# Cross-attention and gated FFN on one core: rearranged input transfers, split query projections, and bias products issued first

## The chip, the core and the metric

One core of one Trainium2 chip runs the whole layer in one launch. The metric is device time in microseconds (us). Three runs of the kernel before gave a median of 397.02 us (396.53 to 397.12). Beside them stands one profiled execution; every duration below is from that one.

## The reference

Eight batches (B) of 112 query tokens (S) and 375 context tokens, width 512; 16 query heads and 4 key/value heads (groups g) of 32 columns; so four query heads (r) share one group. The mask is boolean, one flag for each key.

```python
# _L0_xattn_ref
Q = (query @ Wq).reshape(b, q_len, G, Hpg, dh)
K = (key @ Wk).reshape(b, kv_len, G, dh)
V = (value @ Wv).reshape(b, kv_len, G, dh)
Q = Q / math.sqrt(dh)
scores = jnp.einsum('bqghd,bkgd->bghqk', Q, K)
scores = scores + m * rel[None, None, None]        # slope of the head times (key - query)
scores = jnp.where(mask[:, None, None, None, :], scores, neg)
w = jax.nn.softmax(scores, axis=-1)
out = jnp.einsum('bghqk,bkgd->bqghd', w, V)
...
return out @ Wo
# the layer; the FFN's weights are made ternary in groups of 64
x = x + _L0_xattn_ref(_layernorm(x, axis=-1), ctx_2048, ctx_2048, mask_BxS2_bf1, ...)
x = x + _L0_ffn_ref(_layernorm(x, axis=-1), L0_ffn_w_gate_up, L0_ffn_w_proj)
```

## The kernel before

Each engine has one instruction list, written out by hand, and the lists meet only through semaphores. Nothing reorders them afterwards.

**Start.** SyncE (SP) issues the loads of `wk`, the first context, x tiles 0 to 3, `wv`, x tiles 4 to 6, `wq` and the second context; ScalarE (ACT) issues the identity, the mask, `gm_sb` and the constant rows `k_rows` (four times, L323) and `q_rows` (twice, L325). TensorE (PE) does the keys of batch 0 (L717), its values (L724), turns the seven normalised x tiles of 128 tokens (L829), and then projects queries: `queries(n)` (L731) is one head r for one half of the batches (n 0 to 3 batches 0 to 3, n 4 to 7 batches 4 to 7), each into one PSUM bank of `Q_BANK`. VectorE (DVE) normalises the x tiles (L469, L475), with the power on GpSimd (POOL); ACT copies keys, values, turned tiles and queries out of PSUM (L329, L333, L347, L339).

**Scores twice.** Row scores (queries on the partitions) give DVE the row maxima (`read_max`, L488); key scores (keys on the partitions) go to ACT's exponential (L360). Both are a product of 32 rows for each group g, in f32, and a bias product of 10 or 12 rows in bf16 that adds slope, mask and, for the key scores, the negated maximum. Group g lies on partitions 32g to 32g+31. The eight banks are used as four pairs, B01, B23, B45 and B67: two groups to a pair, so a *quad* of four groups fills two pairs. The names: `row_products` L740, `row_bias` L747, `score_products` L759, `score_biases` L765. A program's f32 matmul appears twice in the trace (two passes), a bf16 one once. So a quad is four products (eight records), then four biases.

**Steps.** `step(b)`, b = 0 to 6, does the key scores of batch b in three chunks c of 125 keys, the row scores of batch b+1 for r = 1 to 3 and of b+2 for r = 0, the keys and values of b+2, the weighted values (L785) and sums (L793), and two chunks of the FFN's weight quantisation. The maxima of a batch are turned on PE (L772), copied by DVE and carried into `q_bias` by four small SP transfers (L215); `max_in` counts them, and PE waits for it ahead of `score_biases(b, 0, ...)`. The four `k_bias<-mask_less` transfers (L229) fill in the mask; PE waits for them and for L323 and L325 once (`bias_in`, `rows_in`), ahead of the first row scores. After the steps come the last batch and the FFN (L1011, L1037), which the change leaves alone.

```python
Q_BANK = (0, 1, 2, 3, 0, 1, 0, 6)
K_FIRST, V_FIRST = (6, 0), (7, 1)
...
row_products(0, 0, 0, B67)
row_products(0, 0, 1, B45)
row_biases(0, 0, B67, B45)
keys(1, K_FIRST[1])
```

## Time and profile before

| | |
|---|---|
| median of three runs | 397.02 us |
| profiled execution, time and span | 396.01 us, of which 394.2 us from first to last instruction |
| PE busy | 372.4 us (94% of the span) |
| DVE, ACT, POOL busy | 275.8, 164.2, 50.3 us |
| chain that ended last | PE 70%, issue 14%, DVE 8%, ACT 4%, DMA 3% of the span |
| from one `keys` of a step to the next | 19.95 us (63.92 to 83.87) |

The page's busy shares are of matmuls whose ends are modelled and that overlap, so PE's 94% says that it is seldom without an instruction, not how much it does. Start times in the timeline tell more: from the start of one instruction to that of the next on PE. The chain of waits follows the last instruction back to what released it.

### The profile page before, as it was taken

To read this page: it belongs to the slowest core of one execution; us is meant where nothing else is said; L and a number is where in the kernel's file an instruction comes from. 1 tells how busy PE (TensorE), PEld (TensorE's weight loads), DVE (VectorE), ACT (ScalarE), POOL (GpSimd) and SP (SyncE) were. 2 spreads that over 40 slices of the span, in tenths; PEclk is the share of its full clock that TensorE was granted. 3 is DMA by queue.
4 is the path that set the end of the run, shared out by engine and by line. 5 is a ranking of instruction groups with operands and counts; after the bars stand their busy time and mean duration, and the time that the engine had idled before them with its cause. 6 is when DMAs were issued, how large, how long until landed. Compare 5 with 4: busy or idle time off the path is not lost.

```text
span 394.2 us, 5813 instructions
## 1 busy us (share of the span) xinstructions
PE 372.4 (94%) x2286; PEld 182.8 (46%) x2304; DVE 275.8 (70%) x466; ACT 164.2 (42%) x240; POOL 50.3 (13%) x47
## 2 busy tenths in 40 slices
PE   7689999999999999999999998999999999999796
PEld 2644544545454545453434455565444444444242
DVE  0801334797979797979878487789978888889501
ACT  1041113818181818181634644356643355334100
POOL 0320010041414141414111000000000000100000
PEclk9699999999999999999999999999999999999999
DMA  8996019980202020000000000000000000000101
GB/s 214 348 172 123 0 55 227 239 172 2 80 0 80 2 73 7 3 0 2 0 2 0 2 1 3 0 2 0 2 1 0 0 2 2 0 27 27 55 27 53
DMA packets 13190, 19.77 MB, mean 50 GB/s; under 512 B 1727, under 2 KB 9279, under 8 KB 13163
## 3 DMA queue, kind: packets, MB, share of 16 engines
q1 hardware_dynamic: 9212, 12.52, 10.3%
q0 software_dynamic: 3152, 6.29, 8.7%
q10 hardware_dynamic: 799, 0.60, 0.7%
q8 instruction: 18, 0.29, 0.3%
q14 instruction: 9, 0.07, 0.1%
HBM read 23.78 MB, written 1.84 MB: 65 GB/s over the span
## 4 chain that ended last, share of the span: by engine, by line
PE 70%; issue 14%; DVE 8%; ACT 4%; DMA 3%; SPq 1%; POOLq 0%; POOL 0%; DVEq 0%; ACTq 0%
PE pair L1011 13%; PE pair L740 7%; PE pair L731 6%; PE pair L806 6%; PE pair L724 6%; PE pair L1037 5%; PE pair L785 5%; PE pair L717 5%; PE pair L793 4%; PE pair L759 4%; DMA wv_sb<-wv 3%; DVE wqo L652 2%; PE pair L800 2%; DVE row_max L488 2%; ACT e_sb L360 2%
## 5 line engine op out<-in xcount | busy, mean ns | idle before, releaser
L1011 PE MATMUL pair<-x2t,w_sb 128*128 128x384 f16 (+1 forms) x512 | 99.6, 352 | 0.0
L488 DVE TENSOR_REDUCE row_max<-pair 112x2 f32<-112x750 f32 x64 | 57.7, 934 | 40.6 <-PE pair L747 40.3
L1011 PEld LDWEIGHTS pair<-x2t,w_sb 128*128 128x128 bf16 x512 | 50.0, 98 | 47.8 <-issue 2.0
L360 ACT ACTIVATE e_sb<-pair 125x896 f32<-125x896 f32 x48 | 42.2, 917 | 17.7 <-PE pair L765 16.9
L740 PE MATMUL pair<-k_sb,q_all 32*112 32x375 f32 x256 | 36.5, 513 | 2.5 <-ACT e_sb L360 1.5
L430 ACT ACTIVATE ffn_f<-pair 128x384 f32<-128x384 f32 (+1 forms) x32 | 17.3, 539 | 32.1 <-PE pair L1011 31.8
L724 PE MATMUL pair<-wv_sb,ctx_sb 128*125 128x128 f32 x192 | 24.9, 291 | 4.3 <-DMA wv_sb<-wv 4.3
L724 PEld LDWEIGHTS pair<-wv_sb,ctx_sb 128*125 128x125 f32 x192 | 24.5, 205 | 6.2 <-DMA wv_sb<-wv 4.9
L510 DVE RECIPROCAL rec<-pair 128x448 f32<-128x448 f32 x8 | 23.6, 2950 | 3.7 <-PE pair L793 3.7
L731 PE MATMUL pair<-xo_t,wqo 128*128 128x448 f32 x64 | 25.4, 547 | 0.8 <-ACT xo_t L347 0.8
L365 ACT ACTIVATE w2abs<-w_sb 128x1024 bf16<-128x1024 bf16 x24 | 25.3, 1056 | 1.1 <-DVE w_hat L524 1.1
L806 PE MATMUL pair<-wqo,xo_t 128*128 128x512 f32 x56 | 25.5, 598 | 0.0
L371 ACT ACTIVATE w_scale<-pair 128x1024 bf16<-128x1024 f32 x24 | 24.4, 1017 | 2.4 <-PE pair L800 2.4
L759 PE MATMUL pair<-q_all,k_sb 32*125 32x448 f32 x192 | 24.8, 580 | 0.0
L740 PEld LDWEIGHTS pair<-k_sb,q_all 32*112 32x112 f32 x256 | 13.4, 170 | 23.2 <-issue 15.4
L286 POOL TENSOR_TENSOR w_hat<-w_hat,w_sb 128x1024 bf16<-128x1024 bf16 x6 | 12.7, 2122 | 85.9 <-DVE row_max L488 85.9
L717 PE MATMUL pair<-ctx_sb,wk_sb 128*128 128x375 f32 x64 | 22.3, 490 | 0.9 <-DMA ctx_sb<-ctx_t 0.9
L785 PE MATMUL pair<-e_sb,v_sb 125*32 125x448 f32 x192 | 23.0, 550 | 0.0
L793 PE MATMUL pair<-e_sb,ones 125*32 125x448 f32 x192 | 22.5, 539 | 0.0
L629 DVE TENSOR_TENSOR ffn_f<-ffn_f 128x384 f32<-128x384 f32 (+1 forms) x30 | 18.5, 618 | 0.1
L1037 PE MATMUL pair<-w_sb,e_sb 128*128 128x512 bf16 x81 | 18.5, 379 | 0.2
L376 ACT ACTIVATE xo_t<-pair 128x448 f32<-128x448 f32 x8 | 4.4, 545 | 33.7 <-PE pair L793 33.7
(96 smaller groups left out, 477.8 us busy)
## 6 DMA issues: line engine op xcount, KB each, us to landing
ctx_sb<-ctx_t SPq DMA_DIRECT2D x8, 750.0 KB, 4.5
w_sb<-w_gu POOLq DMA_DIRECT2D x4, 1024.0 KB, 11.2
w_sb<-w_proj POOLq DMA_DIRECT2D x1, 2048.0 KB, 26.5
x_sb<-x SPq DMA_DIRECT2D x7, 256.0 KB, 9.7
out<-wqo SPq DMA_DIRECT2D x7, 256.0 KB, 2.0
wqo<-wq SPq DMA_DIRECT2D x1, 1024.0 KB, 12.6
wqo<-wo SPq DMA_DIRECT2D x1, 1024.0 KB, 14.3
q_bias<-max_sb SPq DMA_DIRECT2D x32, 1.8 KB
```

What stands on the lines that cost most here:

```text
L360: act.activation(e_v[:, c, 2 * p:2 * p + 2, :], pair[at][0:KC, :, 0:RS], ACT.Exp).then_inc(exp_done, 1)
L488: dve.tensor_reduce(row_max[:, 2 * p:2 * p + 2, r], pair[at][0:S, :, 0:NKEY], AX_X, ALU.max) \
L717: last = pe.matmul(bank[at][:, 0:NKEY], wk_sb[:, c, :], ctx_sb[:, b % 2, c, :], start=(c == 0), stop=(c == KD - 1))
L724: last = pe.matmul(bank[at][0:KC, k * P:(k + 1) * P], ctx_sb[:, b % 2, c, k * KC:(k + 1) * KC], wv_sb[:, c, :], start=(c == 0), stop=(c == ...
L731: last = pe.matmul(bank[Q_BANK[n]][:, 0:HALF], wqo[:, c, r * P:(r + 1) * P], xn_t[:, c, half * HALF:(half + 1) * HALF], start=(c == 0), st ...
L740: pe.matmul(pair[at][0:S, k, 0:NKEY], q_all[strip, b, r * S:(r + 1) * S], k_sb[strip, b % 3, :], start=True, stop=False)
L759: pe.matmul(pair[at][0:KC, k, 0:RS], k_sb[strip, b % 3, c * KC:(c + 1) * KC], q_all[strip, b, :], start=True, stop=False)
L785: pe.matmul(bank[PV][to, 0:RS], v_sb[0:KC, b % 3, c, to], e_v[:, c, g, :], start=(c == 0), stop=(c == NC - 1))
L793: last = pe.matmul(bank[DEN][to, 0:RS], ones[0:KC, 0:DH], e_v[:, c, g, :], start=(c == 0), stop=(c == NC - 1))
L806: last = pe.matmul(bank[OUT_BANK[t]][:, :], o_t[:, r, t * P:(t + 1) * P], wqo[:, r, :], start=(r == 0), stop=(r == R - 1))
L1011: last = pe.matmul(bank[to][:, 0:cols], w_gu_v[:, j, c, col:col + P], x2t[:, part, c, at:at + cols], start=(c == 0 and part == 0), stop=(c ...
L1037: last = pe.matmul(bank[PROJ_BANK[t]][:, :], of(half, c)[:, i * P:(i + 1) * P], w_pr_v[:, c, :], start=(c == 0 and part == 0), stop=(c == ...
```

## The change

The loads `wk`, `wv`, `wq`, `wo` and the contexts are stored in DRAM so that each partition's part is one contiguous run (2,048 bytes for `wk` and `wv`, 8,192 for `wq` and `wo`, 6,000 for a context, where four runs of a quarter of that stood before). `wv` is issued ahead of x, and `wq` ahead of x tiles 4 to 6. ACT issues `k_rows` and `q_rows` after its first key copy. DVE does the mask first and then the x tiles in two groups. PE turns four tiles, projects queries 0 and 1, and mixes queries 2 to 5 and tiles 4 to 6 with the row scores; queries 5, 6 and 7 lie in step 0. Row scores and key scores are issued pair by pair, two biases (which open the accumulation) and then two products, and each pair raises its own semaphore at once; the wait for `max_in` stands ahead of the first pair.

```diff
-        Q_BANK = (0, 1, 2, 3, 0, 1, 0, 6)
+        Q_BANK = (0, 1, 0, 1, 4, 5, 5, 5)
...
             def load_ctx(b):
-                sp.dma_start(ctx_sb[:, b % 2, :, :], ctx_t[b].rearrange("(c p) n -> p c n", p=P)).then_inc(ctx_in[b % 2], 16)
+                sp.dma_start(ctx_sb[:, b % 2, :, :], ctx_t[b].rearrange("p (c n) -> p c n", c=KD)).then_inc(ctx_in[b % 2], 16)
...
-            sp.dma_start(wk_sb[:, :, :], wk.rearrange("(c p) n -> p c n", p=P)).then_inc(wk_in, 16)
+            sp.dma_start(wk_sb[:, :, :], wk.rearrange("p (c n) -> p c n", c=KD)).then_inc(wk_in, 16)
             load_ctx(0)
+            sp.dma_start(wv_sb[:, :, :], wv.rearrange("p (c n) -> p c n", c=KD)).then_inc(wv_in, 16)
             for t in range(4):
                 load_x(t)
-            sp.dma_start(wv_sb[:, :, :], wv.rearrange("(c p) n -> p c n", p=P)).then_inc(wv_in, 16)
+            sp.dma_start(wqo[:, :, :], wq.rearrange("p (c n) -> p c n", c=KD)).then_inc(wq_in, 16)
             for t in range(4, NT):
                 load_x(t)
-            sp.dma_start(wqo[:, :, :], wq.rearrange("(c p) n -> p c n", p=P)).then_inc(wq_in, 16)
             load_ctx(1)
...
             pool.wait_ge(wq_in, 16)
+            pool.wait_ge(x_in[NT - 1], 16)
             pool.wait_ge(ctx_in[1], 16)
...
-            for g in range(G):
-                act.dma_start(k_bias[DH * g + 1:DH * g + AROWS, :], k_rows).then_inc(rows_in, 16)
-            for s in range(2):
-                act.dma_start(q_bias[:, s, :], q_rows).then_inc(rows_in, 16)
...
-            copy_keys(0, K_FIRST[0])
-            copy_values(0, V_FIRST[0])
-            for t in range(NT):
+            def turned(t):
                 act.wait_ge(xt_done, t + 1)
                 act.activation(xn_t[:, :, t * P:(t + 1) * P], bank[4 + t % 2][:, :].rearrange("p (c n) -> p c n", c=KD),
                                ACT.Copy).then_inc(xt_copied, 1)
-            for n in range(4):
-                copy_queries(n)
+            copy_keys(0, K_FIRST[0])
+            for g in range(G):
+                act.dma_start(k_bias[DH * g + 1:DH * g + AROWS, :], k_rows).then_inc(rows_in, 16)
+            for s in range(2):
+                act.dma_start(q_bias[:, s, :], q_rows).then_inc(rows_in, 16)
+            copy_values(0, V_FIRST[0])
+            for t in range(4):
+                turned(t)
+            copy_queries(0)
+            copy_queries(1)
+            copy_queries(2)
+            turned(4)
+            turned(5)
+            copy_queries(3)
+            turned(6)
             copy_keys(1, K_FIRST[1])
             copy_values(1, V_FIRST[1])
-            for n in range(4, 2 * R):
-                copy_queries(n)
+            copy_queries(4)
...
+                if b == 0:
+                    copy_queries(6)
                 if b + 2 < B:
-                    copy_values(b + 2, 5)
+                    copy_values(b + 2, 5 if b else 4)
                 copy_means(2 * b + 1, B01)
+                if b == 0:
+                    copy_queries(7)
...
-                if t == 3:
-                    dve.wait_ge(mask_in, 16)
-                    dve.tensor_scalar(mask_less[:, :], mask_u8[:, :], -1.0, None, ALU.add).then_inc(mask_ready, 1)
+            def normalised(first, last):
+                for t in range(first, last + 3):
...
+            dve.wait_ge(mask_in, 16)
+            dve.tensor_scalar(mask_less[:, :], mask_u8[:, :], -1.0, None, ALU.add).then_inc(mask_ready, 1)
+            normalised(0, 3)
+            normalised(4, NT - 1)
...
-            maxima(0, 0, B67, B45)
-            maxima(0, 1, B23, B67)
-            maxima(0, 2, B45, B23)
-            maxima(0, 3, B67, B45)
+            for r in range(R):
+                maxima(0, r, B67, B23)
             split_max(0)
-            copy_max(0, 2)
+            copy_max(0, 5)
...
-            def row_products(b, r, p, at):
-                for k in range(2):
-                    g = 2 * p + k
-                    strip = slice(DH * g, DH * (g + 1))
-                    pe.matmul(pair[at][0:S, k, 0:NKEY], q_all[strip, b, r * S:(r + 1) * S], k_sb[strip, b % 3, :],
-                              start=True, stop=False)
...
+            def row_scores(b, r, p, at):
                 for k in range(2):
                     g = 2 * p + k
                     rows = slice(DH * g, DH * g + XROWS)
-                    last = pe.matmul(pair[at][0:S, k, 0:NKEY], q_bias[rows, b % 2, r * S:(r + 1) * S],
-                                     k_bias_v[rows, b, :], start=False, stop=True)
+                    pe.matmul(pair[at][0:S, k, 0:NKEY], q_bias[rows, b % 2, r * S:(r + 1) * S], k_bias_v[rows, b, :],
+                              start=True, stop=False)
+                for k in range(2):
+                    strip = slice(DH * (2 * p + k), DH * (2 * p + k + 1))
+                    last = pe.matmul(pair[at][0:S, k, 0:NKEY], q_all[strip, b, r * S:(r + 1) * S], k_sb[strip, b % 3, :],
+                                     start=False, stop=True)
                 last.then_inc(mx_done, 1)
 
-            def row_biases(b, r, *at):
-                for p in range(2):
-                    row_bias(b, r, p, at[p])
-
-            def score_products(b, c, p, at):
+            def key_scores(b, c, p, at):
                 for k in range(2):
                     g = 2 * p + k
-                    strip = slice(DH * g, DH * (g + 1))
-                    pe.matmul(pair[at][0:KC, k, 0:RS], k_sb[strip, b % 3, c * KC:(c + 1) * KC], q_all[strip, b, :],
+                    rows = slice(DH * g, DH * g + AROWS)
+                    pe.matmul(pair[at][0:KC, k, 0:RS], k_bias_v[rows, b, c * KC:(c + 1) * KC], q_bias[rows, b % 2, :],
...
-
-            def score_biases(b, c, *at):
-                for g in range(G):
-                    rows = slice(DH * g, DH * g + AROWS)
-                    last = pe.matmul(pair[at[g // 2]][0:KC, g % 2, 0:RS], k_bias_v[rows, b, c * KC:(c + 1) * KC],
-                                     q_bias[rows, b % 2, :], start=False, stop=True)
-                    if g % 2:
-                        last.then_inc(sc_done, 1)
+                for k in range(2):
+                    strip = slice(DH * (2 * p + k), DH * (2 * p + k + 1))
+                    last = pe.matmul(pair[at][0:KC, k, 0:RS], k_sb[strip, b % 3, c * KC:(c + 1) * KC], q_all[strip, b, :],
+                                     start=False, stop=True)
+                last.then_inc(sc_done, 1)
...
+            def first_rows(r):
+
+                pe.wait_ge(q_copied, r + 1)
+                if r:
+                    pe.wait_ge(mx_read, row_pairs(0, r - 1, 0))
+                row_scores(0, r, 0, B67)
+                if r:
+                    pe.wait_ge(mx_read, row_pairs(0, r - 1, 1))
+                row_scores(0, r, 1, B23)
+
+            for t in range(4):
+                turn(t)
             pe.wait_ge(wq_in, 16)
-            pe.wait_ge(xt_copied, NT)
-            for n in range(4):
-                queries(n)
-
+            pe.wait_ge(xt_copied, 4)
+            queries(0)
+            queries(1)
             pe.wait_ge(rows_in, 16 * (G + 2))
             pe.wait_ge(bias_in, 16 * G)
             pe.wait_ge(v_copied, 1)
-            pe.wait_ge(q_copied, 1)
-            row_products(0, 0, 0, B67)
-            row_products(0, 0, 1, B45)
-            row_biases(0, 0, B67, B45)
+            first_rows(0)
+            queries(2)
+            turn(4)
+            turn(5)
+            first_rows(1)
+            pe.wait_ge(q_copied, 2)
+            queries(3)
+            turn(6)
+            first_rows(2)
...
+            pe.wait_ge(id16_ready, 1)
+            pe.wait_ge(xt_copied, NT)
+            turn_max(0, 5)
             pe.wait_ge(k_copied, 2)
+            pe.wait_ge(v_copied, 2)
+            row_scores(1, 0, 0, B01)
+            row_scores(1, 0, 1, B23)
             queries(4)
...
-                    pe.wait_ge(q_copied, 2 * R)
-                row_products(nxt, 2, 0, B67)
+                    pe.wait_ge(max_copied, 1)
+                    queries(5)
+                row_scores(nxt, 2, 0, B67)
...
-                score_products(b, 0, 0, B23)
+                pe.wait_ge(max_in[b % 2], max_uses(b))
+                key_scores(b, 0, 0, B23)
                 pe.wait_ge(mx_read, row_pairs(nxt, 2, 1))
-                score_products(b, 0, 1, B01)
-                pe.wait_ge(max_in[b % 2], max_uses(b))
-                score_biases(b, 0, B23, B01)
-                row_products(nxt, 3, 0, B67)
-                row_bias(nxt, 3, 0, B67)
+                key_scores(b, 0, 1, B01)
+                row_scores(nxt, 3, 0, B67)
                 pe.wait_ge(exp_done, score_pairs(b, 0, 0))
...
                 if b:
                     pe.wait_ge(rec_done, b)
+                else:
+                    pe.wait_ge(q_copied, 6)
+                    queries(6)
+                    pe.wait_ge(k_copied, 3)
                 if more:
-                    values(b + 2, 5)
...
-            score_products(last, 0, 0, B23)
-            pe.wait_ge(max_copied, B)
-            score_products(last, 0, 1, B67)
             pe.wait_ge(max_in[last % 2], max_uses(last))
-            score_biases(last, 0, B23, B67)
+            key_scores(last, 0, 0, B23)
+            key_scores(last, 0, 1, B67)
...
     a = np.asarray
+
+    def by_row(w):
+
+        return w.reshape(*w.shape[:-2], KD, P, w.shape[-1]).swapaxes(-3, -2).reshape(*w.shape[:-2], P, -1)
+
     arrays = {
         "x": a(x).reshape(TOK, D),
-        "ctx_t": a(ctx_2048).transpose(0, 2, 1),
+        "ctx_t": by_row(a(ctx_2048).transpose(0, 2, 1)),
```

PE at the start, from the turned tiles (`pair<-id_sb,e_sb`) to the first row scores and the second keys (`pair<-ctx_sb,wk_sb`), before; the four tile pairs of rows ahead of it read the same.

```order
L829 MATMUL pair<-id_sb,e_sb 128x128 [waits xt_copied,xn_done]
L829 MATMUL pair<-id_sb,e_sb 128x128 x3
L731 MATMUL pair<-xo_t,wqo 128x448 [waits xt_copied,wq_in]
L731 MATMUL pair<-xo_t,wqo 128x448 x15
L740 MATMUL pair<-k_sb,q_all 112x375 [waits v_copied,q_copied,bias_in,rows_in]
L740 MATMUL pair<-k_sb,q_all 112x375 x3
L747 MATMUL pair<-k_bias,q_bias 112x375 x4
L717 MATMUL pair<-ctx_sb,wk_sb 128x375 [waits ctx_in1]
```

The same place now.

```order
L746 MATMUL pair<-xo_t,wqo 128x448 [waits xt_copied,wq_in]
L746 MATMUL pair<-xo_t,wqo 128x448 x7
L755 MATMUL pair<-k_bias,q_bias 112x375 [waits v_copied,q_copied,bias_in,rows_in]
L755 MATMUL pair<-k_bias,q_bias 112x375
L759 MATMUL pair<-k_sb,q_all 112x375 x2
L755 MATMUL pair<-k_bias,q_bias 112x375 x2
L759 MATMUL pair<-k_sb,q_all 112x375 x2
L746 MATMUL pair<-xo_t,wqo 128x448 x4
L835 MATMUL pair<-id_sb,e_sb 128x128 [waits xt_copied,xn_done]
L835 MATMUL pair<-id_sb,e_sb 128x128 x3
L835 MATMUL pair<-id_sb,e_sb 128x128 [waits xt_copied,xn_done]
```

Two queries (eight matmuls) instead of four stand ahead of the first row scores, the third query and tiles 4 and 5 behind them, and each quad alternates two biases and two products.

ACT from its first copy, before: the constant rows are issued ahead of it.

```order
L323 DMA k_bias<-k_rows 11x3000 x4
L325 DMA q_bias<-q_rows 128x448 x2
L329 ACT_TABLE_LOAD
L329 ACTIVATE k_sb<-pair 128x375 [waits kt_done]
L333 ACTIVATE v_sb<-pair 125x384 [waits v_done]
L347 ACTIVATE xo_t<-pair 128x4x128 [waits xt_done] x7
L339 ACTIVATE q_all<-pair 128x4x112 [waits q_done] x4
```

And now.

```order
L326 ACT_TABLE_LOAD
L326 ACTIVATE k_sb<-pair 128x375 [waits kt_done]
L347 DMA k_bias<-k_rows 11x3000 x4
L349 DMA q_bias<-q_rows 128x448 x2
L330 ACTIVATE v_sb<-pair 125x384 [waits v_done]
L342 ACTIVATE xo_t<-pair 128x4x128 [waits xt_done] x4
L336 ACTIVATE q_all<-pair 128x4x112 [waits q_done] x3
```

The six issues moved behind the key copy, and four tile copies instead of seven stand ahead of the first query copy.

PE in step 0, from the keys to the first key scores (`pair<-q_all,k_sb`), before.

```order
L717 MATMUL pair<-ctx_sb,wk_sb 128x375 [waits ctx_in0]
L717 MATMUL pair<-ctx_sb,wk_sb 128x375 x3
L759 MATMUL pair<-q_all,k_sb 125x448 [waits mx_read]
L759 MATMUL pair<-q_all,k_sb 125x448
L759 MATMUL pair<-q_all,k_sb 125x448 [waits mx_read]
L759 MATMUL pair<-q_all,k_sb 125x448
L765 MATMUL pair<-q_bias,k_bias 125x448 [waits max_in0]
L765 MATMUL pair<-q_bias,k_bias 125x448 x3
```

And now.

```order
L732 MATMUL pair<-ctx_sb,wk_sb 128x375 [waits ctx_in0,q_copied]
L732 MATMUL pair<-ctx_sb,wk_sb 128x375 x3
L767 MATMUL pair<-q_bias,k_bias 125x448 [waits max_in0,mx_read]
L767 MATMUL pair<-q_bias,k_bias 125x448
L771 MATMUL pair<-q_all,k_sb 125x448 x2
L767 MATMUL pair<-q_bias,k_bias 125x448 [waits mx_read]
L767 MATMUL pair<-q_bias,k_bias 125x448
L771 MATMUL pair<-q_all,k_sb 125x448 x2
```

The wait for `max_in` moved from the biases, behind four products, to the quad's first instruction.

## Rows read from the trace of the kernel before

**Rows 1.** The page: granted clock of TensorE, 40 slices of 9.86 us, tenths.
```profile
PEclk9699999999999999999999999999999999999999
```

**Rows 2.** Windows, first query to step 0's keys: length, busy by engine, clock, DMA.
```profile
24.50:63.92 39.42, 38.38 (x181) 19.27 (x181) 11.30 (x16) 6.27 (x11) 2.96 (x4) 1.00 0.46 95
```

**Rows 3.** Timeline, 0 to 37 us: start, length, instruction, [idle before it, who ended it].
```profile
2.29 1.65 ACTq L323 DMA_DIRECT2D k_bias<-k_rows  x4
3.97 0.91 ACTq L325 DMA_DIRECT2D q_bias<-q_rows  x2
6.72 2.77 PE L717 MATMUL pair<-ctx_sb,wk_sb 128*128 128x375 f32 x8 [0.93 <-DMA ctx_sb<-ctx_t]
9.53 0.48 ACT L329 ACTIVATE k_sb<-pair 128x375 f32<-128x375 f32 x1 [3.34 <-PE pair L717]
11.00 0.69 DVE L469 BATCH_NORM_STATS2 stats<-x_sb 128x6 f32<-128x512 f32 x1 [2.09 <-DMA x_sb<-x]
12.71 0.55 DVE L475 TENSOR_SCALAR e_sb<-x_sb,mv,rstd 128x512 f32<-128x512 f32 x1
13.76 5.30 PE L724 MATMUL pair<-wv_sb,ctx_sb 128*125 128x128 f32 x24 [4.27 <-DMA wv_sb<-wv]
19.54 1.09 ACT L347 ACTIVATE xo_t<-pair 128x512 f32<-128x512 f32 x2
20.28 1.11 PE L829 MATMUL pair<-id_sb,e_sb 128*128 128x128 f32 x8 [0.34 <-ACT xo_t L347]
20.94 1.09 ACT L347 ACTIVATE xo_t<-pair 128x512 f32<-128x512 f32 x2 [0.32 <-PE pair L829]
24.50 12.27 PE L731 MATMUL pair<-xo_t,wqo 128*128 128x448 f32 x32 [0.78 <-ACT xo_t L347]
```

**Rows 4.** Windows, columns as in rows 2; the last two are DMA share and GB/s.
```profile
3.00:6.00 3.00, 2.79 (x4) 0.35 (x2) 0.00 (x0) 1.10 (x1) 0.00 (x0) 1.00 1.10 366
6.00:10.00 4.00, 2.77 (x8) 1.44 (x8) 0.69 (x1) 0.66 (x2) 0.00 (x0) 1.00 1.07 213
26.00:31.00 5.00, 5.00 (x15) 2.51 (x14) 0.00 (x0) 0.76 (x2) 0.00 (x0) 1.00 1.06 212
```

**Rows 5.** Line L229, the mask's four transfers: issue, and time to landing.
```profile
L229 SPq DMA_DIRECT2D k_bias<-mask_less x4: 813/824/1026, 14.7 to 17.5; - x4
DMA to landing us min/median/max: 5.7/6.0/6.4
```

**Rows 6.** Timeline of PE, 36 to 64 us.
```profile
41.40 2.88 PE L724 MATMUL pair<-wv_sb,ctx_sb 128*125 128x128 f32 x24
...
56.66 0.90 PE L740 MATMUL pair<-k_sb,q_all 32*112 32x375 f32 x8 [0.63 <-ACT q_all L339]
...
62.94 0.57 PE L740 MATMUL pair<-k_sb,q_all 32*112 32x375 f32 x2 [0.40 <-DVE row_max L488]
62.96 0.36 PE L747 MATMUL pair<-k_bias,q_bias 10*112 10x375 bf16 x2
63.35 0.48 PE L740 MATMUL pair<-k_sb,q_all 32*112 32x375 f32 x2
```

**Rows 7.** The chain of waits in steps: start, length, what.
```profile
45.27 3.20 PE pair L731 x8
...
82.95 0.83 PE pair L740 x8
83.78 0.16 PE pair L747 x4
...
86.67 0.96 PE pair L759 x8
```

**Rows 8.** Lines L747 and L740: duration of one in ns, least/median/most.
```profile
L747 PE MATMUL pair<-k_bias,q_bias x128: 317/318/362, 37.4 to 190.2; 10*112 10x375 bf16 x128
L740 PE MATMUL pair<-k_sb,q_all x256: 471/474/565, 36.7 to 189.9; 32*112 32x375 f32 x128
```

**Rows 9.** Timeline of SP's issues, 81 to 85 us.
```profile
81.67 2.61 SPq L215 DMA_DIRECT2D q_bias<-max_sb  x4
```

More of the change, by code:

```diff
@@ L823, in _, with turn @@
             pe.wait_ge(id_in, 16)
-            for t in range(NT):
+            def turn(t):
                 pe.wait_ge(xn_done, t + 1)
@@ L924, in step @@
                     pe.wait_ge(rec_done, b)
+                else:
+                    pe.wait_ge(q_copied, 6)
+                    queries(6)
+                    pe.wait_ge(k_copied, 3)
                 if more:
-                    values(b + 2, 5)
+                    values(b + 2, 5 if b else 4)
                 else:
@@ L930, in step @@
                 group_means(2 * b + 1, B01)
+                if b == 0:
+                    pe.wait_ge(q_copied, 7)
+                    queries(7)
                 pe.wait_ge(mean_copied, 2 * b + 1)
-                score_products(b, 2, 0, B23)
+                key_scores(b, 2, 0, B23)
                 pe.wait_ge(exp_done, score_pairs(b, 1, 1))
-                score_products(b, 2, 1, B67)
-                score_biases(b, 2, B23, B67)
+                key_scores(b, 2, 1, B67)
                 if more:
@@ L974, in _ @@
             pe.wait_ge(exp_done, score_pairs(last, 0, 0))
-            score_products(last, 1, 0, B23)
+            key_scores(last, 1, 0, B23)
             pe.wait_ge(exp_done, score_pairs(last, 0, 1))
-            score_products(last, 1, 1, B67)
-            score_biases(last, 1, B23, B67)
+            key_scores(last, 1, 1, B67)
             weighted_values(last, 0)
@@ L983, in _ @@
             pe.wait_ge(exp_done, score_pairs(last, 1, 0))
-            score_products(last, 2, 0, B23)
+            key_scores(last, 2, 0, B23)
             pe.wait_ge(exp_done, score_pairs(last, 1, 1))
-            score_products(last, 2, 1, B67)
-            score_biases(last, 2, B23, B67)
+            key_scores(last, 2, 1, B67)
             weighted_values(last, 1)
```

94 lines of the change are left out of this document (31 added, 63 removed).

## Prediction

> **What bounds the kernel now.** I read the page first, then the windows, the timeline of the start, PE's timeline up to step 0, and the chain of waits in a step. From the first query at 24.50 us to step 0's keys at 63.92 PE is busy 38.38 of 39.42 us at full clock [rows 2], and steps and FFN are PE's too. The start is not. PE waited 4.27 us for `wv`, which SP had queued behind four x tiles, and then ran the first values in 5.30 us [rows 3] where the second ones took 2.88 [rows 6]: the granted clock of that slice is 0.6 [rows 1]. Seven tile copies on ACT, pairs 1.40 us apart (19.54 to 20.94), then stood before the first query [rows 3]. So time comes off by starting the queries sooner, and in a step only by what PE issues. The sum is made against the profiled execution, 396.01 us with a span of 394.2; the median of the runs, 397.02, is 1.01 more, and the saving is taken off that.
>
> **First query.** The first keys wait for `wk` and the first context, still the first two loads, so I leave them at 6.72. `wv` is now third; the values follow at 9.5 and take 2.88 at full clock [rows 6], or 5.30 if it falls [rows 3], which would put ACT's copy of the values 2.2 us later. ACT's chain: key copy done at 10.01; then the six issues that moved behind it, 2.29 to 4.88 before, so 2.59 us, done at 12.6 (values done by 12.4, so this wait is ACT's own); values' copy, as long as the keys', 13.1; two tile copies, two more 1.40 later, 1.09 long: 15.6; query at 15.7 [rows 3]. DVE's chain: the first context landed by 6.7 after 1.03 MB; at 366 GB/s [rows 4] two x tiles and `wv` (0.79 MB) put x tile 1 near 8.8 (an estimate). From the start of its statistics to the end of the first normalised tile it was 2.26 (11.00 to 13.26), each further tile costs at least 0.69 + 0.55 [rows 3]; the fourth is done near 15.1, turned and copied by 16.3. Between 15.7 and 16.4 I take 16.0: 8.5 us sooner than 24.50. `wq`, 3.39 MB into the queue, is there by then (9.3 us at 366 GB/s, from about 3.8: 13.1).
>
> **From there to step 0's keys.** Before: 39.42 us [rows 2]. Off: two queries, now in step 0, 2 x 3.20 [rows 7]; the wait for a query copy, 0.63 [rows 6]; the half quad at 62.94, which waited 0.40 for the maxima with half of the array empty [rows 6], about 0.9 in all (a query now lies in that place). Added: three turned tiles, 1.11 for two [rows 3], 1.7; queries that no longer follow each other, three times 3.20 less a quarter of 12.27 [rows 7, 3], 0.4; the wait for the copy of batch 1's values right behind them, an ACT copy of 0.48 and handovers less the turned maxima that cover a part, 0.45 (bounds 0.2 and 0.8). The quads give 7 x 0.05 back (below). Sum: 39.42 - 6.40 - 0.63 - 0.9 + 1.7 + 0.4 + 0.45 - 0.35 = 33.7.
>
> **The first row scores may wait.** They need L323's and L325's rows and the mask's four transfers. Two queries (6.3 us) after 16.0 PE is there at 22.3. The mask's last transfer was issued at 17.5 and landed 6 us later, at 23.5 [rows 5]. DVE makes the mask sooner now, but its transfers stand in SP's queue behind the same 4.9 MB. The constant rows went at 6 to 10 us, when the rate was 213 GB/s with the engines as full as at 366 before [rows 4]; now they disturb `wq`, the last x tiles and the second context instead, which lie ahead of the mask. I take a landing at 23.0, a wait of 0.7; bounds 0 (20.5) and 1.7 (24).
> The Trainium skill, DMA: Bandwidth & Descriptors, section "Issuing engines are not separate DMA queues", says that transfers from SP, ACT and POOL run on the same 16 engines and interleave, and only the issue time is saved. The 213 GB/s of rows 4 agree; by it the late issue on ACT moves a cost and doesn't remove it, as taken here.
>
> So step 0's keys start at 16.0 + 33.7 + 0.7 = 50.4, not 63.92. Step 0 then has queries 6 and 7 besides (query 5 is in the 33.7): their banks were copied long before, and ACT reaches their copies between exponentials that it does anyway: 6.3. Net: 63.92 - 50.4 - 6.3 = 7.2 saved.
>
> **Bias first.** A quad takes 0.83 + 0.16 [rows 7] either way. What a group opens with is what shows its weight load: a first product lasts 565 ns against 474, a first bias 362 against 318 [rows 8]. The biases' load is shorter by 0.05, and the next product's load then lies under the bias. Four groups of a step stand on its path (rows 1, 2 and 3, first key chunk); the others meet DVE, which paces that stretch. 7 steps x 4 x 0.05 = 1.4, and 0.1 in the last batch; bounds 0 and 2.4. That each pair raises its semaphore at once gains nothing where both pairs start together.
> The wait for `max_in` is new ahead of the products; behind it stand two whole chunks and all that follows. SP's four issues end at 84.28 [rows 9], the key scores start at 86.67 [rows 7]. A landing within 2.4 us is hidden, and the small transfers need less by all that PE shows; 0 taken, the cover lost only if more than 2 us of PE's work between them went.
>
> Total: 7.2 + 1.5 = 8.7. 396.01 - 8.7 = 387.3 in a profile, 397.02 - 8.7 = **388.3** as a median.
>
> **Rivals.**
> *Long rows are slow.* The only steady stream of rows over 2 KB before, the weights (rows of 4 KB), ran at 212 GB/s with full engines, the short ones at 366 [rows 4]. If the contexts and `wq` (2.59 MB up to the mask) now go at 212, that is 12.2 us instead of 7.1, the mask lands 5.1 later, and PE waits for it: 393.4. For: the row. Against: those transfers came from POOL, in another kind of queue.
> *The pairs of a quad no longer overlap (slower).* A quad is fast because four groups use four strips of the array at once. If an issued product that waits for its own strip's bias holds up the other pair, the second pair runs after the first: strip 0's bias, its two passes, then strip 1's second, 0.16 and 0.31 apiece, end near 1.9 instead of 0.99. About 36 groups have both pairs ready together (six before step 0, r = 2 and 0 and chunks 0 and 2 of the steps, three at the end): 36 x 0.8 to 0.9 = 29 to 32 us, 388.3 + 30 = 418. It decides from 8.7 / 36 = 0.24 a group. Against: at 62.94 the program has second passes ahead of two biases, and the biases started at 62.96, the passes at 63.35 [rows 6]; a strip's queue holds up no other. But there one pass waited in a strip, and now two do.
> The Trainium skill, TensorE: Matmul & The Clock Gate, Part 3, "The mechanism", says that matmuls start and end strictly in program order and that only weight loads overtake. By that rule this rival's 418 would come true. The rows at 62.96 and 63.35 don't agree with it.
> *A small lag.* If the second pair starts one bias (0.16) later: 36 x 0.16 = 5.8, so 394.1.
>
> **Chances.** Forecast 0.60, with a range of its own of 385.3 to 390.5 (first query 15.2 to 17.5, mask wait 0 to 1.7, quads 0 to 2.4). Long rows 0.17. Small lag 0.08. Pairs one after the other 0.09. Losses that leave 396 to 398, 0.06: the clock falls in the tile phase and the mask is late together. 0.2% of 397 is 0.8 us, about what a measurement of this kernel can tell from no change. Faster: 0.60 + 0.17 + 0.08 + 0.01 = 0.86; same 0.05; slower 0.09. Of the range, 384.5 to 394.5 leaves out the serial pairs, the 396 to 398 and a tail below.
>
> **What would show it.** First query at 15.2 to 17.5; values of 2.9 us right behind the keys; a wait of 0 to 1.7 ahead of the first row scores, put down to the mask's transfers or the constant rows; step 0's keys near 50, step 1's near 76; from then on 19.7 to 19.9 a step instead of 19.95. Wrong: a wait of over 3 us there (long rows), a first context that lands after 8, a step longer than 20 (pairs that don't overlap), a clock below 1 after 16 us.

## The result: 386.75 us, and the profile after

The changed kernel took 386.75 us (median of four runs, 386.5 to 387.9) against 397.02: a ratio of 0.975 (95% interval 0.973 to 0.977), 10.3 us less. Its profiled execution took 386.82 with a span of 384.7 (before: 396.01 and 394.2). So 9.2 us can be followed from one profile to the other; most of the remaining 1.1 is that the profiled execution of before lay 1.0 under its median.

Lines of the page of the kernel after: span, granted clock, and from its sixth part x, with the median us from issue to landing last.

```profile
span 384.7 us, 5825 instructions
PEclk9999999999999999999999999999999999999999
x_sb<-x SPq DMA_DIRECT2D x7, 256.0 KB, 5.8
```

The clock is full in every slice; before, the second slice had 0.6 [rows 1]. The start of the program on PE (timeline: start, length, line, tiles, count, and in brackets the idle time before it and what ended it):

```profile
6.29 3.17 PE L732 MATMUL pair<-ctx_sb,wk_sb 128*128 128x375 f32 x8
9.30 2.78 PE L739 MATMUL pair<-wv_sb,ctx_sb 128*125 128x128 f32 x24
...
14.35 0.65 PE L835 MATMUL pair<-id_sb,e_sb 128*128 128x128 f32 x4 [0.43 <-DVE e_sb L490]
15.79 6.25 PE L746 MATMUL pair<-xo_t,wqo 128*128 128x448 f32 x16 [0.78 <-ACT xo_t L342]
23.15 0.39 PE L755 MATMUL pair<-k_bias,q_bias 10*112 10x375 bf16 x4 [1.11 <-DMA q_bias<-q_rows]
...
40.94 0.39 PE L755 MATMUL pair<-k_bias,q_bias 10*112 10x375 bf16 x4 [0.52 <-ACT v_sb L330]
...
50.19 2.79 PE L732 MATMUL pair<-ctx_sb,wk_sb 128*128 128x375 f32 x8
...
75.89 1.53 PE L732 MATMUL pair<-ctx_sb,wk_sb 128*128 128x375 f32 x4
```

These answer to [rows 3, 6]. The values follow the keys at once (before: 4.27 us for `wv`). The fourth turned tile waits for DVE, so DVE's chain sets the first query: 15.79 where it was 24.50. Ahead of the first row scores stand 1.11 us of waiting for a transfer, and 0.52 for the copy of batch 1's values. Step 0's keys start at 50.19 (before 63.92), step 1's at 75.89 (83.87, in the table of before).

So 7.98 us are gained by step 1's keys. From there a step takes 19.69 us on average instead of 19.95, which gives 4 x 0.26 by the last keys; the stretch from those to the FFN gives another 0.5; the FFN's length is the same to 0.02.

The 1.11 us stand beside `q_rows` in the trace, but that is a guess of the profile among transfers. The mask's last transfer was issued at 9.6 and landed 13.5 us later:

```profile
L229 SPq DMA_DIRECT2D k_bias<-mask_less x4: 812/824/1026, 6.7 to 9.6; - x4
...
DMA to landing us min/median/max: 12.6/13.5/13.8
```

That is 23.06 us, and PE went on at 23.15. The semaphore of the constant rows had its last update in this trace at 22.50. So the mask ended the wait; without it, 0.46 us would have been left for the constant rows (the two queries were done at 22.04). The windows show why the transfers took so long (columns as in [rows 2, 4]; the last three are the granted clock, the DMA engines' busy share and GB/s):

```profile
6.00:10.00 4.00, 4.00 (x16) 2.54 (x16) 2.55 (x8) 0.48 (x1) 0.56 (x1) 1.00 1.06 414
...
13.00:18.00 5.00, 3.50 (x14) 2.08 (x15) 3.61 (x13) 1.83 (x4) 1.65 (x3) 1.00 1.07 237
18.00:22.00 4.00, 4.00 (x11) 1.71 (x9) 1.10 (x4) 0.55 (x1) 0.72 (x2) 1.00 1.11 164
```

Between 6 and 10 us the long rows move at 414 GB/s. From 13 to 22, with the constant rows and the mask under way, the engines are as full and move about half of that.

### The profile page after: what moved, and what is told of

It is laid out like the page before. It is cut to its first block, busy times and chain, and to the rows that moved or that the text cites. A ratio compares the mean times of both kernels' runs of the same rounds, so it can differ in the third digit from the quotient of the medians.

```text
span 384.7 us, 5825 instructions
## 1 busy us (share of the span) xinstructions
PE 367.4 (96%) x2286; PEld 179.4 (47%) x2304; DVE 275.6 (72%) x466; ACT 163.9 (43%) x240; POOL 50.2 (13%) x47
## 3 DMA queue, kind: packets, MB, share of 16 engines
q0 software_dynamic: 3152, 6.29, 9.1%
## 4 chain that ended last, share of the span: by engine, by line
PE 70%; issue 14%; DVE 8%; ACT 3%; DMA 3%; ACTq 0%; POOLq 0%; POOL 0%; DVEq 0%
PE pair L1010 14%; PE pair L811 6%; PE pair L732 6%; PE pair L759 6%; PE pair L1036 6%; PE pair L790 5%; PE pair L746 5%; PE pair L739 5%; PE pair L798 4%; PE pair L771 3%; DMA q_bias<-q_rows 3%; PE pair L755 3%; DVE wqo L667 2%; PE pair L805 2%; ACT e_sb L368 2%
## 5 line engine op out<-in xcount | busy, mean ns | idle before, releaser
L759 PE MATMUL pair<-k_sb,q_all 32*112 32x375 f32 x256 | 33.0, 473 | 0.0
L739 PEld LDWEIGHTS pair<-wv_sb,ctx_sb 128*125 128x125 f32 x192 | 22.1, 188 | 1.9 <-issue 0.9
L732 PE MATMUL pair<-ctx_sb,wk_sb 128*128 128x375 f32 x64 | 22.7, 497 | 0.0
L771 PE MATMUL pair<-q_all,k_sb 32*125 32x448 f32 x192 | 22.5, 534 | 0.0
L739 PE MATMUL pair<-wv_sb,ctx_sb 128*125 128x128 f32 x192 | 22.4, 273 | 0.0
L533 DVE TENSOR_SCALAR w_scale<-w_scale 128x1024 bf16<-128x1024 bf16 x24 | 10.1, 422 | 13.2 <-ACT w_scale L379 13.2
L755 PE MATMUL pair<-k_bias,q_bias 10*112 10x375 bf16 x128 | 16.0, 357 | 3.2 <-ACT e_sb L368 1.6
L680 DVE SCALAR_TENSOR_TENSOR wqo<-pair,x_sb 128x512 f32<-128x512 f32 x7 | 4.8, 689 | 19.3 <-PE pair L1036 19.3
```

What stands on the lines that cost most here:

```text
L732: last = pe.matmul(bank[at][:, 0:NKEY], wk_sb[:, c, :], ctx_sb[:, b % 2, c, :], start=(c == 0), stop=(c == KD - 1))
L739: last = pe.matmul(bank[at][0:KC, k * P:(k + 1) * P], ctx_sb[:, b % 2, c, k * KC:(k + 1) * KC], wv_sb[:, c, :], start=(c == 0), stop=(c == ...
L759: last = pe.matmul(pair[at][0:S, k, 0:NKEY], q_all[strip, b, r * S:(r + 1) * S], k_sb[strip, b % 3, :], start=False, stop=True)
L771: last = pe.matmul(pair[at][0:KC, k, 0:RS], k_sb[strip, b % 3, c * KC:(c + 1) * KC], q_all[strip, b, :], start=False, stop=True)
```

## The experiments

Three groups: what the order within a quad does, what each part of the start does, and what can be had beyond the change. All times are medians; the kernel before ran beside each group (396.77, 397.17 and 396.57 us).

### Bias first, alone and left out

The kernel before, with `row_scores` and `key_scores` of the changed kernel, and with its place of the wait for `max_in`, instead of the old products and biases (one place of many):

```diff
-                row_products(nxt, 1, 0, B01)
+                row_scores(nxt, 1, 0, B01)
                 pe.wait_ge(mx_read, row_pairs(nxt, 0, 1))
-                row_products(nxt, 1, 1, B23)
-                row_biases(nxt, 1, B01, B23)
+                row_scores(nxt, 1, 1, B23)
```

> The kernel before with the bias products of each pair opening it and nothing else. Theory (weight load of a product hidden under the bias ahead of it): six groups of a step start their successor 0.04 to 0.05 us sooner, so a step falls from 19.95 to about 19.69 and the whole run by 7.5 x 0.26 = 1.95 and 0.3 before step 0: about 394.8 us against 397.0. Rival (the steps of the changed kernel gained from the three bank pairs that the start leaves, not from the order within a pair): steps stay at 19.95 and the time within 0.3 us of before.

395.04 us, a ratio of 0.995 (0.993 to 0.997); a step took 19.68 us in its trace, as the theory has it. The median gained 1.7 where 2.2 were expected, with executions spread from 393.3 to 396.2. The trace shows where the rest went in that execution: the FFN began 2.06 us sooner (221.43 for 223.49), but from there to the end it took 172.17 us instead of 170.72, with the granted clock at 0.72 from 365 to 370 us, where PE waits four times for DVE.

The changed kernel with the old order (both pairs' products, then four biases):

```diff
+            def row_scores(b, r, p, at):
+                row_products(b, r, p, at)
+                if b and r == 3:
+                    row_bias(b, r, p, at)
+                elif p == 0:
+                    opened.append(at)
+                else:
+                    row_biases(b, r, opened.pop(), at)
```

> The changed kernel with the old order inside a quad (both pairs' products, then the four biases), all else as changed. Theory: the start keeps its 8 us, a step goes back from 19.69 to 19.95, about 388.9 us (8.1 less than before). Rival: the order inside a quad does nothing and the time stays at 386.8.

389.07 us, 0.981 (0.979 to 0.982): a step is 19.95 us again, the start keeps most of its gain. But this edit also lets go of the pairs' own issue and release. The next one keeps those and turns only the order inside a pair (row scores shown, key scores alike):

```diff
             def row_scores(b, r, p, at):
+                row_products(b, r, p, at)
+                row_bias(b, r, p, at)
```

> The changed kernel, each pair still issued on its own with its own semaphore, but with its products ahead of its biases. Theory (a step gains because a bias opens each bank, and the next product's weight load lies under it): a step takes 19.95 us as with the old order, gate_up starts near 216.4. Rival (a step gains because a pair is issued and released by itself): 19.69 us a step, gate_up near 214.

389.57 us, 0.982 (0.978 to 0.986). Its timeline over a step (its keys are L732, its row products L755, its row biases L762):

```profile
95.49 0.91 PE L755 MATMUL pair<-k_sb,q_all 32*112 32x375 f32 x8
96.21 0.35 PE L762 MATMUL pair<-k_bias,q_bias 10*112 10x375 bf16 x4
96.49 2.79 PE L732 MATMUL pair<-ctx_sb,wk_sb 128*128 128x375 f32 x8
...
116.45 0.90 PE L732 MATMUL pair<-ctx_sb,wk_sb 128*128 128x375 f32 x2
```

and of the changed kernel (row biases L755, row products L759):

```profile
94.63 0.39 PE L755 MATMUL pair<-k_bias,q_bias 10*112 10x375 bf16 x4
94.83 0.81 PE L759 MATMUL pair<-k_sb,q_all 32*112 32x375 f32 x8
95.58 2.79 PE L732 MATMUL pair<-ctx_sb,wk_sb 128*128 128x375 f32 x8
...
115.26 1.21 PE L732 MATMUL pair<-ctx_sb,wk_sb 128*128 128x375 f32 x3
```

From the quad's first instruction to the keys behind it: 1.00 us with products first, 0.95 with biases first. From keys to keys: 19.96 and 19.68. So the step's gain is the order inside a pair: issuing and releasing by pairs alone gives none of it. That it is the weight load of a product, hidden under the bias, fits the durations (the longest stretch of products falls from 0.91 to 0.81) and was not tested by itself.

### The parts of the start

The weights and contexts in rows as before (`"(c p) n -> p c n"` in the five loads, and `by_row` returning its argument):

> The changed kernel with weights and contexts in DRAM as before (rows of 512, 1500 and 2048 bytes instead of 2048, 6000 and 8192). Theory (the order of the loads and of PE's work makes the gain, rows are worth little): the first keys start 0.4 us later (6.7 instead of 6.3), the mask lands later by at most 0.5, so 387.2 to 387.7 us. Rival 1 (long rows are worth more, since the wait for the mask's rows ends the start): mask 2 us later, 389. Rival 2 (long rows are slow, as the weights' 212 GB/s suggested): the mask lands 1 us or more sooner and the time falls to 385.7 or less.

387.84 us, 0.978 (0.976 to 0.979): 1.1 us slower than the changed kernel, a little more than the theory allowed. The first keys came at 6.64 instead of 6.29, the first query at 16.40, and the mask's last transfer landed 0.9 later, at 23.95. From 6 to 10 us the short rows moved at 368 GB/s, the long ones at 414. So long rows are worth about 1 us; that they are slow is refuted. (In the profiled execution the clock fell as well, and the two queries took 7.95 us. The other four executions, at a mean granted clock of 1.000, took 387.63 to 388.38.)

The constant rows issued by ACT at the start, as before:

```diff
             act.dma_start(gm_sb[:, :], group_mean).then_inc(gm_in, 16)
+            for g in range(G):
+                act.dma_start(k_bias[DH * g + 1:DH * g + AROWS, :], k_rows).then_inc(rows_in, 16)
+            for s in range(2):
+                act.dma_start(q_bias[:, s, :], q_rows).then_inc(rows_in, 16)
...
             copy_keys(0, K_FIRST[0])
-            for g in range(G):
...
```

> The changed kernel with the constant rows issued by ACT at the start, as in the kernel before. Theory (their cost goes where they go): they slow the first context, the values' weights and x, so the first query starts 0.5 to 1.5 us later than 15.79, but the mask lands sooner, near 19, and the wait of 1.11 goes: first row scores at 22.6 to 23.6 and 386.3 to 387.2 us. Rival (moving them behind the key copy was needed for the start): first row scores at 25 and 388.6. Rival (the move was idle): first query at 15.8, no wait, 385.6.

392.23 us, 0.987 (0.984 to 0.990): 5.5 us slower than the changed kernel, more than any of the expectations. PE's timeline, one line of its page on x, and windows (columns: length; busy time and count of PE, PEld, DVE, ACT, POOL; granted clock; DMA share; GB/s):

```profile
8.57 2.78 PE L739 MATMUL pair<-wv_sb,ctx_sb 128*125 128x128 f32 x24
13.97 0.63 PE L835 MATMUL pair<-id_sb,e_sb 128*128 128x128 f32 x4 [2.62 <-DVE e_sb L490]
...
19.61 9.13 PE L746 MATMUL pair<-xo_t,wqo 128*128 128x448 f32 x16 [0.78 <-ACT xo_t L346]
28.66 0.39 PE L755 MATMUL pair<-k_bias,q_bias 10*112 10x375 bf16 x4
...
x_sb<-x SPq DMA_DIRECT2D x7, 256.0 KB, 9.9
...
4.00:10.00 6.00, 5.74 (x25) 3.22 (x24) 0.18 (x1) 1.76 (x2) 0.00 (x0) 1.00 1.04 259
10.00:13.00 3.00, 1.36 (x13) 1.16 (x11) 2.05 (x5) 0.49 (x1) 0.32 (x1) 1.00 1.05 339
13.00:18.00 5.00, 3.14 (x14) 2.13 (x15) 3.76 (x13) 1.60 (x3) 1.91 (x4) 0.72 1.04 410
18.00:22.00 4.00, 3.22 (x8) 1.62 (x8) 3.06 (x11) 0.79 (x2) 1.35 (x3) 0.50 1.11 156
```

The constant rows slow x (a median of 9.9 us to land, 5.8 in the changed kernel). DVE starts late, PE waits 2.62 us for the first tile, and the first query comes 3.8 us later. Then the price rises: the clock, granted at 1.00 until 13 us, falls to 0.50 behind that idle stretch (the traces show no level but these two; a value between them is an average over a window), and the two queries take 9.13 us instead of 6.25. The wait of 1.11 is gone: 3.82 + 2.88 - 1.11 is 5.6, and the first row scores come 5.5 us later. But the mask landed at 22.94, and not near 19 as the theory had it: the loads ahead of it in SP's queue were later themselves. In this combination the late issue is worth half of the whole change by the medians; the six executions lie between 390.47 and 393.51, with mean granted clocks from 0.996 to 0.983, so that the shortest of them lost 3.7 us and the longest 6.8.

The values' weights alone moved to the third place, in the kernel before:

```diff
+            sp.dma_start(wv_sb[:, :, :], wv.rearrange("(c p) n -> p c n", p=P)).then_inc(wv_in, 16)
             for t in range(4):
                 load_x(t)
-            sp.dma_start(wv_sb[:, :, :], wv.rearrange("(c p) n -> p c n", p=P)).then_inc(wv_in, 16)
```

> The kernel before with the values' weights third in SP's queue, ahead of x, and nothing else. Theory (in the kernel before the seventh turned tile sets the first query, not the values): PE's wait of 4.27 us and the slow clock go, but the first query stays within 0.5 us of 24.50 and the time within 0.5 of before. Rival (the values' wait sets the start): the first query comes 2 us or more sooner, 394.8 us.

398.51 us, 1.0035 (1.0017 to 1.0054): slower. The theory's first query was right (24.53), its time, within 0.5 us of before, was not:

```profile
9.28 2.78 PE L724 MATMUL pair<-wv_sb,ctx_sb 128*125 128x128 f32 x24
15.08 0.88 PE L829 MATMUL pair<-id_sb,e_sb 128*128 128x128 f32 x4 [3.01 <-DVE e_sb L475]
...
24.53 14.47 PE L731 MATMUL pair<-xo_t,wqo 128*128 128x448 f32 x32 [0.78 <-ACT xo_t L347]
...
15.00:24.00 9.00, 7.56 (x28) 4.79 (x28) 6.48 (x22) 3.80 (x7) 3.41 (x7) 0.52 0.89 263
24.00:32.00 8.00, 7.47 (x14) 3.71 (x15) 0.00 (x0) 0.92 (x2) 1.54 (x2) 0.69 0.92 180
```

The values no longer fill the time until x arrives, so PE waits 3.01 us there instead of 4.27 earlier. The clock falls later (0.52 from 15 to 24) and is still at 0.69 on average under the first queries; the four take 14.47 us where they took 12.27 [rows 3]. So alone this edit loses; the changed kernel without it was not run.

The mask's four transfers ahead of the second context:

```diff
-            load_ctx(1)
             sp.wait_ge(mask_ready, 1)
             for g in range(G):
                 sp.dma_start(k_bias[DH * g:DH * g + 1, :], mask_less[:, :]).then_inc(bias_in, 16)
+            load_ctx(1)
```

> The changed kernel with the mask's four transfers issued ahead of the second context on SP. Theory (the 1.11 us ahead of the first row scores was the mask's transfers, landed at 23.06, behind the second context): they land near 18 to 20, the wait goes, 385.6 us. Rival (the constant rows q_rows, which the profile names, end that wait): the wait stays at about 1.1 us and the time at 386.8.

388.91 us, 0.980 (0.979 to 0.982): 2.2 us slower than the changed kernel. The mask's transfers (a view of their line), PE's wait, and two windows:

```profile
L228 SPq DMA_DIRECT2D k_bias<-mask_less x4: 813/829/1023, 6.3 to 9.1; - x4
...
DMA to landing us min/median/max: 10.1/10.4/10.6
...
24.13 0.39 PE L755 MATMUL pair<-k_bias,q_bias 10*112 10x375 bf16 x4 [2.01 <-DMA q_bias<-q_rows]
...
13.00:18.00 5.00, 3.45 (x14) 2.08 (x15) 2.31 (x8) 1.52 (x3) 1.10 (x2) 1.00 1.18 100
...
360.00:370.00 10.00, 9.49 (x36) 3.86 (x37) 1.65 (x3) 0.33 (x1) 0.00 (x0) 0.83 0.07 26
```

The mask landed by 19.7, as the theory said, and the wait grew all the same: now it is the constant rows that are last (their semaphore's last update at 24.08, PE at 24.13). With both kinds under way together the rate fell to 100 GB/s. So neither theory held alone; both transfers stood close behind one another, and moving one ahead pushed the other back. Of the 2.6 us between the two traces this is 1.0; the other 1.6 lie at the end of the program, where the clock fell to 0.83; the last group returns to that.

The four-tile start, and the place of `wq` and the mask in the lists, were not taken back by themselves. The traces give a size: the first query came at 24.53 in the kernel before with `wv` third, at 19.61 in the changed kernel with early constant rows, and at 15.79 in the changed kernel. That is 3.8 us for the late constant rows and 4.9 for all else that differs. Of those an estimated 3.8 are the three turned tiles fewer, which came 1.27 us apart in the first of these traces (16.28 to 20.09 for three).

### Beyond the change

Of the constant rows only what batches 0 and 1 read at the old place, the rest from SP behind the third context, on a semaphore of its own:

```diff
-                act.dma_start(k_bias[DH * g + 1:DH * g + AROWS, :], k_rows).then_inc(rows_in, 16)
-            for s in range(2):
-                act.dma_start(q_bias[:, s, :], q_rows).then_inc(rows_in, 16)
+                act.dma_start(k_bias[DH * g + 1:DH * g + AROWS, 0:2 * NKEY], k_rows[:, 0:2 * NKEY]).then_inc(rows_in, 16)
+            act.dma_start(q_bias[:, 0, :], q_rows).then_inc(rows_in, 16)
```

> The changed kernel; of the constant rows only what batches 0 and 1 read of k_rows (1500 of 6000 bytes a row) and one of the two copies of q_rows are loaded at the old place, the rest from SP behind the third context. Theory (the copies of the constant rows and the mask's small pieces slow everything that is in flight between 13 and 22 us, and the mask stands behind that): the mask lands 2 us or more sooner, before 22.0, where PE has done two queries; the 1.11 us wait goes, 385.6 us. Rival (the mask's own 480 pieces of 50 bytes are what is slow): it lands at 22 to 23 as before, the wait stays above 0.5 and the time at 386.2 to 386.8.

and with the mask split in the same way:

> As the kernel with the constant rows split, and of the mask too only the part of batches 0 and 1 (120 of 480 pieces) at the old place. Theory: no wait is left in either, the same 385.6 us. Rival (the mask's own pieces are slow): only this one loses the wait, 385.6, and the one with the split rows alone keeps it.

In both traces the wait is gone: the first row scores start at 21.87 and 21.74. The second one's rows, with the window in which the changed kernel moved 237 GB/s, and two more windows, of the first and of the second kernel:

```profile
15.56 6.25 PE L754 MATMUL pair<-xo_t,wqo 128*128 128x448 f32 x16 [0.78 <-ACT xo_t L351]
21.74 0.39 PE L763 MATMUL pair<-k_bias,q_bias 10*112 10x375 bf16 x4
...
13.00:18.00 5.00, 3.61 (x15) 2.05 (x15) 3.87 (x12) 1.19 (x2) 1.58 (x3) 1.00 1.05 347
...
16.00:20.00 4.00, 4.00 (x12) 2.00 (x11) 2.31 (x9) 0.54 (x1) 2.09 (x4) 1.00 1.07 105
...
16.00:20.00 4.00, 4.00 (x12) 2.09 (x11) 2.46 (x9) 0.54 (x1) 2.51 (x5) 1.00 1.07 232
```

So fewer constant rows are enough to end the wait: with the mask's pieces as they were, its last transfer landed at 20.43 instead of 23.06. The rival, that only the mask's own pieces are slow, is refuted as it was put. But the pieces are not free: with the rows alone split, the engines were full from 16 to 20 us and moved 105 GB/s; with the mask's early pieces cut to a quarter as well they moved 232, and the early ones had landed by 17.74. The profiled executions took 385.11 and 385.03 us, 1.7 and 1.8 less than that of the changed kernel (their spans 1.1 and 1.4 less). The medians were 386.54 and 386.78, with executions from 385.0 to 388.7: not to be told from the changed kernel's. By the mean granted clock of each execution there is a gain: the four at 0.999 and above took 385.0 to 385.2 us, and six such executions of the changed kernel 386.5 to 386.9; the other eight, at 0.991 to 0.996, took 386.4 to 388.7.

That spread led to the end of the program. There PE waits four times, 2.1 us in all, for DVE at the last four chunks of projection tile 3 (kernel after: one of them, their window and the one behind):

```profile
359.41 0.60 PE L1036 MATMUL pair<-w_sb,xo_t 128*128 128x512 bf16 x2 [0.72 <-DVE xo_t L673]
...
350.00:360.00 10.00, 8.06 (x35) 2.98 (x33) 9.73 (x16) 4.41 (x7) 0.00 (x0) 1.00 0.08 28
360.00:370.00 10.00, 9.77 (x46) 4.51 (x47) 1.52 (x3) 0.00 (x0) 0.00 (x0) 1.00 0.14 52
```

Here the clock stayed at 1.00 behind those waits; in the kernel with the mask first it fell to 0.83 in the same ten microseconds. Part of tile 4 can run there:

```diff
-            for t in range(1, NT):
-                project(t)
+            project(1)
+            project(2)
+            project(3, range(0, KH - 4))
+            project(4, range(0, KH - 4))
+            project(3, range(KH - 4, KH))
+            project(4, range(KH - 4, KH))
+            project(5)
+            project(6)
```

The changed kernel ran again beside it:

> The changed kernel once more, unchanged, so that the next two can be compared with it on one chip. 386.8 us; a step of 19.69; the four projections that wait for DVE near 357 to 360 us, and in some executions a lower granted clock behind them, 1.5 to 2 us.

387.01 us, 0.975 (0.972 to 0.978).

> The changed kernel; of the projections, tile 4's first twelve chunks now run between tile 3's first twelve and its last four. Theory (PE waits 2.1 us for DVE between those four, and the clock falls behind that in some executions, which spreads the times): the wait goes, 2.1 us less, and the spread of the executions shrinks: 384.6 us with all within 0.6. Rival (the end is set by DVE and the stores): nothing changes, 386.8.

384.02 us, 0.968 (0.965 to 0.971), clear of the changed kernel's interval; six executions from 383.93 to 384.63, where the changed kernel had 386.53 to 387.90. The wait is gone from the trace (PE is busy 10.00 of the 10 us from 350 to 360). The medians differ by 3.0 us, the spans of the two traces, both at full clock, by 2.5, and their FFNs, from the first instruction to the end, by 2.8 (170.68 and 167.88); the wait was 2.1, and what the rest is was not taken apart. The narrower spread fits a clock that no longer falls there; neither of the two traces shows such a fall.

> The interleaved projections and the split constant rows and mask together. Theory (the two gains are in places that don't touch): 1.4 us less than the interleaved one alone, since the first row scores start at 21.74 instead of 23.15: 383.2 us. Rival (what starts earlier waits later): as the interleaved one.

383.15 us, 0.965 (0.962 to 0.968): the fastest of all, 13.4 us under before, but against the interleaved kernel alone the intervals overlap. Three executions took 382.2 to 382.4, at mean granted clocks of 0.999 and 1.000, three 383.9 to 384.0, at 0.994 to 0.996. The profiled one is of the second group, and shows what takes the gain back:

```profile
15.59 7.95 PE L754 MATMUL pair<-xo_t,wqo 128*128 128x448 f32 x16 [0.78 <-ACT xo_t L351]
23.47 0.39 PE L763 MATMUL pair<-k_bias,q_bias 10*112 10x375 bf16 x4
...
16.00:20.00 4.00, 4.00 (x8) 1.82 (x7) 2.49 (x9) 0.00 (x0) 2.51 (x5) 0.58 1.00 226
```

## Why the prediction held, and the step that failed

**The first query.** Forecast 16.0, measured 15.79. The keys came 0.43 sooner than I left them; the values took 2.78 at full clock right behind them; of the two chains DVE's was the last, as forecast.

**To step 0's keys.** Forecast 33.7 + 0.7 behind the first query, measured 34.40. That it fits so closely is luck, for inside small misses cancel: the wait for the mask was 1.11 (0.7), that for the copy of the values 0.52 (0.45), the three turned tiles 1.50 (1.7), and of the four queries behind other work two took 3.11 and two 3.20 (3.20).

**The mask.** Forecast to land at 23.0, landed at 23.06. The place in the queue was right, the weight of what lies around it was not seen: with the constant rows split it lands at 20.4, and PE waits for nothing. Nor was it seen that the constant rows would land just ahead of it, at 22.50, so that an earlier mask alone gains little.

**The constant rows: the step that failed.** I wrote that their late issue "moves a cost and doesn't remove it", and drew that from the Trainium skill, DMA: Bandwidth & Descriptors, section "Issuing engines are not separate DMA queues". What the page says holds in these runs: transfers issued by ACT share the engines with SP's, and the 259 and 237 GB/s show it. My conclusion from it was wrong. For the mask alone it held: it landed at 22.94 with the rows early and at 23.06 with them late. But at the start the cost lies ahead of x, on the chain to the first query, with the clock's fall behind it (5.5 us); behind the key copy it lies ahead of the mask, where two queries cover all but 1.1 us. My x tile "near 8.8" (it landed at 8.2) already assumed the loads undisturbed, so the sum had this gain in it without naming it.

**The clock.** I took full clock for the values and priced the rest of the start at full clock too, with no row to say that it would hold. That came true in the trace, in part by luck: with waits of PE of 0.62, 0.62 and 0.78 us ahead of the first query it also held in the kernel with the constant rows split (two queries in 6.25 us), and with 0.61, 0.62 and 0.78 it fell in the kernel with products first (0.50 from 16 to 18 us, two queries in 7.72). `wv` alone in third place shows that it need not have: there the first query kept its time and the four queries took 2.2 us longer, at a lower clock.

**The quads.** Forecast four groups of a step at 0.05, so 19.7 to 19.9; measured 19.69, 0.26 less. Which groups gain was not right: six of a step's seven give 0.04 to 0.05 each. Row 3, which I had counted, gives nothing, as its second pair waits for an exponential with either order (0.21 and 0.23 us); row 0 and the second and third key chunks, which I had left to DVE, gain as well. From step 0's keys on that gives 1.8 us (5 x 0.26 to the last keys, 0.5 from there to the FFN) where I had 1.5. The two queries in step 0 cost 25.70 - 19.69 = 6.01, forecast 6.3.

**The total.** 7.7 before the steps (forecast 7.2) and 1.8 in them (1.5) make the 9.5 us of the spans; 8.7 was forecast. The median moved by 10.3, the 0.8 more mostly because the profiled execution of before lay under its median.

**The rivals.** Long rows are not slow: 414 GB/s where the short ones had 366 [rows 4]. The pairs overlap, with the waits between them too, and a quad takes 0.95 us where it took 0.99, so there is no small lag. The first pair's biases, its products' first passes, the second pair's biases and then the rest, at r = 1 of step 1:

```profile
72.11 0.36 PE L755 MATMUL pair<-k_bias,q_bias 10*112 10x375 bf16 x2
72.31 0.48 PE L759 MATMUL pair<-k_sb,q_all 32*112 32x375 f32 x2
72.38 0.36 PE L755 MATMUL pair<-k_bias,q_bias 10*112 10x375 bf16 x2
72.58 0.79 PE L759 MATMUL pair<-k_sb,q_all 32*112 32x375 f32 x6
```

Two of the six at 72.58 are the second passes of the first pair, which the program has ahead of the biases at 72.38; the first pair's semaphore is raised by one of them. The Trainium skill, TensorE: Matmul & The Clock Gate, Part 3, "The mechanism", has matmuls start and end in program order. The starts in these rows don't agree, where the passes lie in other strips of the array than the biases.

## What to carry to other kernels

Ask of a transfer what stands behind it in the engines, not only when it is needed: half a megabyte of constant rows cost 5.5 us more ahead of the activations than ahead of the mask, there still a wait of 1.1, and none once two thirds of it came later. Where a group of matmuls accumulates several products, try opening it with the cheap one: here that gave 0.04 to 0.05 us a group. An edit that removes a wait of PE can lose if it only moves the idle time to where the clock's fall meets more work; look at the granted clock behind each wait.

## What the runs showed of the hardware

The copies of the constant rows cut the rate of everything in flight, with the engines as full as before: to 259 GB/s from 4 to 10 us in the kernel with the rows early, where the one with the mask first, whose rows went later, moved 398. The mask's 480 pieces of 50 bytes do it too: in the same kernel with the rows early all constant rows had landed by 14.92, and from 18 to 22 us it moved 156 GB/s. With both under way it was 100 GB/s (13 to 18 us, mask first). Whether source or destination is the cause wasn't tried.

A short fall of the clock behind PE's waits comes in some executions of a kernel and not in others. In the traces it cost up to 1.7 us under the first two queries (7.95 instead of 6.25, at 0.58 from 16 to 20 us). In the changed kernel such a fall at that place would be nearly free, since PE waits there until 23.1 for the mask anyway: in the trace of the kernel with products first the clock was down too, and the first row scores came at 23.47. That fits a gain of 1.4 us from taking the wait away in some executions and of none in others. Of the three kernels with split rows, the executions that took longer are those with a mean granted clock under 0.999; where in the program it fell is not shown outside the traces.
